# A windowed-attention and depthwise-convolution kernel: convolution bands laid out by transfers, and three changes of order

### Which function is being tuned?

```python
# x: 64 images of 56 x 56 pixels with 192 channels, f32
def _gn(v, G=32, eps=1e-5):               # group norm: 32 groups of 6 channels
    g = v.reshape(B_, H_, W_, G, C_ // G)
    m = jnp.mean(g, axis=(1, 2, 4), keepdims=True)
    s = jnp.var(g, axis=(1, 2, 4), keepdims=True)
    return ((g - m) / jnp.sqrt(s + eps)).reshape(v.shape)

def _L0_conv_ref(x, ...):                 # windows of 7x7 shifted by 3, 6 heads of 32
    qkv = (xw @ qkv_w + qkv_b)            # 192 -> 576
    attn = jnp.einsum('bwihd,bwjhd->bwhij', q * HD ** -0.5, k)
    attn = jax.nn.softmax(attn + bias + mask, axis=-1)
    out = jnp.einsum('bwhij,bwjhd->bwihd', attn, v)
    return out @ proj_w + proj_b

def _L1_conv_ref(x, w, b):                # 3x3, depthwise, 'SAME'
    return jax.lax.conv_general_dilated(x, w, ..., feature_group_count=192) + b

x = x + _L0_conv_ref(_gn(x), ...)
x = x + _L1_conv_ref(_gn(x), ...)
```

### Which lines change?

`make_bands` goes. In its place the matrix is laid out by transfers: GpSimd clears `bands`, its first 96 partitions are copied to a new DRAM tensor `bands_m`, nine transfers of 28 x 64 single elements put each tap on its diagonal there, and one transfer brings the whole back at slot (0, 4). The 32 partitions of the edge and fill rows are written by GpSimd from `taps_t` in slot (0, 3) (`fixed_bands`), and two small transfers clear two of their entries. The fixed rows of `Z4` and of `classes` now take 19 partitions instead of 7. `fold` and `setup_projection` move up to slot (-1, 6), ahead of VectorE's wait for the second image. `make_scales` and `scales_from` move from the start of their slot to its middle, ahead of the second half's scores and bias. On ScalarE both parts of `normalise` come before `evacuate_qk(2)` and before the first tap, while `wrap` and the odd first taps move to the end of the slot.

```diff
@@ -119,7 +119,9 @@
         scales = sb("scales", [128, 2, TAIL])
+        taps_t = scales[:, 1, :]
         centre_tap = sb("centre_tap", [128, HALF])
+        bands_m = nc.dram_tensor("bands_m", [96, TAIL, HALF], f32)
         x1_rows = nc.dram_tensor("x1_rows", [2, RP, TAIL, CP], f32)
...
@@ -429,22 +426,35 @@
-            sp.wait_ge(taps_clear, 1)
-            for dh in range(3):
-                for dw in range(3):
-                    t = 3 * dh + dw
-                    sp.dma_start(place_tap[t:t + 1, 32:160], ident_d[32 * dw + dh:32 * dw + dh + 1, :]).then_inc(taps_loaded, 16)
-            one = ident_d[0:1, 0:1].unsqueeze(2)
-            with nc.allow_non_contiguous_dma(reason="single ones"):
+            def load_bands():
+
+                sp.wait_ge(bands_clear, 1)
+                sp.dma_start(bands_m[:, :, :], bands[0:96, :, :]).then_inc(bands_zeroed, 16)
+
+                with nc.allow_non_contiguous_dma(reason="taps of 64 channels"):
+                    for h in range(2):
+                        sp.dma_start(taps_t[96 + h:114 + h:2, :], convw[0:64, 1, :].rearrange("c t -> t c")).then_inc(taps_loaded, 16)
+                sp.dma_start(taps_t[114:115, :], Z4[127:128, 0, 0:TAIL]).then_inc(taps_loaded, 16)
+                sp.wait_ge(bands_zeroed, 16)
+                flat = bands_m[:, :, :].rearrange("p c m -> (p c m)")
+                wide = TAIL * HALF
                 for t in range(9):
-                    for h in range(2):
-                        v0, v1 = int(t < 3 and h == 0), 3 - int(t > 5 and h == 1)
-                        col = 96 + 2 * (t % 3) + h
-                        sp.dma_start(edge_tap[t:t + 1, v0:v1, col:col + 1],
-                                     one.to_broadcast([1, v1 - v0, 1])).then_inc(taps_loaded, 16)
-                sp.dma_start(edge_tap[9:10, :, 102:103], one.to_broadcast([1, 3, 1])).then_inc(taps_loaded, 16)
-            with nc.allow_non_contiguous_dma(reason="nine taps of 64 channels"):
-                sp.dma_start(taps_t[0:9, :], convw[0:64, 1, :].rearrange("c t -> t c")).then_inc(taps_loaded, 16)
+                    dh, dw = t // 3, t % 3
+                    at = (32 * dw + dh) * wide
+                    dst = flat[at:at + HALF * (wide + 1)].rearrange("(m x) -> m x", x=wide + 1)[:, 0:wide]
+                    dst = dst.rearrange("m (c k) -> m c k", k=HALF)[:, :, 0:1]
+                    src = convw[0:64, 1, t:t + 1].unsqueeze(0).to_broadcast([HALF, TAIL, 1])
+                    with nc.allow_non_contiguous_dma(reason="a tap on the diagonal"):
+                        sp.dma_start(dst, src).then_inc(bands_placed, 16)
+
+            def take_bands():
+                sp.wait_ge(bands_placed, 16 * 9)
+                sp.dma_start(bands[0:96, :, :], bands_m[:, :, :]).then_inc(bands_loaded, 16)
+
+                sp.wait_ge(fixed_rows, 1)
+                with nc.allow_non_contiguous_dma(reason="one row of every channel"):
+                    for p, m in ((96, 0), (109, HALF - 1)):
+                        sp.dma_start(bands[p:p + 5:2, :, m:m + 1], Z4[0:3, 0, 0:TAIL].unsqueeze(2)).then_inc(bands_loaded, 16)
...
@@ -487,11 +495,11 @@
                     sp.wait_ge(rows_clear, 32)
-                    sp.wait_ge(patterns, 16 * 14)
+                    sp.wait_ge(patterns, 16 * 12)
                 buf = chunk_buf(j)
                     sp.wait_ge(resid, 4 * ALL)
-                    sp.dma_start(buf[96:103, :], Z4[96:103, 0, :]).then_inc(arrived, 16)
+                    sp.dma_start(buf[96:115, :], Z4[96:115, 0, :]).then_inc(arrived, 16)
                 elif j >= 2:
@@ -524,6 +532,9 @@
                     clear_rows()
+                    load_bands()
+                if (n, r) == (0, 4):
+                    take_bands()
                 if r == 3 and 1 <= m < IMAGES:
@@ -711,23 +722,11 @@
-            def make_bands():
-
-                pe.wait_ge(taps_loaded, 16 * 29)
-                for b, bank_ in enumerate((psO[:, 0, :], psO[:, 1, :], psR[:, 0, :], psR[:, 1, :])):
-                    for i in range(7):
-                        m = 7 * b + i
-                        cols = slice(i * TAIL, (i + 1) * TAIL)
-                        v = 0 if m == 0 else 2 if m == HALF - 1 else 1
-                        mm(bank_[:, cols], place_tap[:, 32 - m:160 - m], taps_t[:, :], start=True, stop=False)
-                        last = mm(bank_[:, cols], edge_tap[:, v, :], taps_t[:, :], start=False, stop=True)
-                    last.then_inc(band_sums, 1)
-
             def make_scales(n):
                 pe.wait_ge(factors_made, 3 * n + 3)
-                pe.wait_ge(biased, upto(4, n * STRIPS + LAG_SCALES - LAG_SCORES - 1, 4))
-                for i, at in enumerate((0, 102, 96)):
+                pe.wait_ge(biased, upto(4, n * STRIPS + LAG_SCALES - LAG_SCORES, 2))
+                for i, at in enumerate((0, 114, 96)):
                     last = mm(psS[:, 0, SC0:SC0 + TAIL], classes[:, at:at + 128], factors[:, i, :],
@@ -772,12 +771,8 @@
                 p1 = stage(n, r, LAG_PROJ + 1)
-                if (n, r) == (-1, STRIPS - 1):
-                    fold()
-                    make_bands()
                 if (n, r) == (0, 0):
-                    pe.wait_ge(bands_out, 4)
                     pe.wait_ge(w_low, 1)
@@ -791,8 +786,6 @@
                     pe.wait_ge(gn[0], upto(GN_DVE[0], a2[0], 8, IMAGES - 1))
-                if scaled_image(n, r) is not None:
-                    make_scales(scaled_image(n, r))
                 if live(*s):
@@ -809,6 +802,8 @@
                     averages(0, a1[0], 1)
+                    if a1[0] == 0:
+                        fold()
                 if live(*o):
@@ -817,6 +812,8 @@
                     averages(1, p[0], 0)
+                if scaled_image(n, r) is not None:
+                    make_scales(scaled_image(n, r))
                 if live(*s):
@@ -867,12 +864,6 @@
             A(wth[:, :], wf, ACT.Copy).then_inc(w_high, 1)
-            for b, bank_ in enumerate((psO[:, 0, :], psO[:, 1, :], psR[:, 0, :], psR[:, 1, :])):
-
-                act.wait_ge(band_sums, b + 1)
-                A(bands[:, :, 7 * b:7 * b + 7].rearrange("p c m -> p m c"),
-                  bank_[:, 0:7 * TAIL].rearrange("p (m c) -> p m c", m=7), ACT.Copy).then_inc(bands_out, 1)
-
             def normalise(n, r, tl):
@@ -1022,18 +1013,13 @@
                     evacuate_pt(*o, 2)
+                if live(*m):
+                    normalise(*m, 0)
+                    normalise(*m, 1)
+                if live(*b):
+                    evacuate_qk(*b, 2)
                 if streamed(*cm, MAIN_DRAIN) and cm[1] == 0:
                     first_tap(*cm)
-                if live(*m):
-                    normalise(*m, 0)
-                if live(*b):
-                    evacuate_qk(*b, 2)
-                if live(*p) and p[1] % 2:
-                    wrap(p[0], p[1] // 2)
-                if streamed(*cn, MAIN_DRAIN) and cn[1] in (2, 4, 6):
-                    first_tap(*cn)
-                if live(*m):
-                    normalise(*m, 1)
                 if live(*o):
@@ -1047,8 +1033,12 @@
                     split(*m)
+                if live(*p) and p[1] % 2:
+                    wrap(p[0], p[1] // 2)
                 if live(*b):
                     evacuate_v(*b, 1)
+                if streamed(*cn, MAIN_DRAIN) and cn[1] in (2, 4, 6):
+                    first_tap(*cn)
                 if chunk_at(n, r) is not None:
...
@@ -1085,10 +1072,12 @@
                 nc.gpsimd.memset(x1main(b, 54, 1, 0, XW), 0.0)
-            for first, end, value in ((0, 96, 1.0), (96, 198, 0.0), (198, 204, -1.0), (204, 230, 0.0)):
+            for first, end, value in ((0, 96, 1.0), (96, 210, 0.0), (210, 228, -1.0), (228, 242, 0.0)):
                 nc.gpsimd.memset(kt_all[:, 0, first:end], value)
             nc.gpsimd.memset(Z4[:, :, :], 0.0).then_inc(z4_clear, 1)
+            nc.gpsimd.memset(bands[:, :, :], 0.0)
+            nc.gpsimd.memset(taps_t, 0.0).then_inc(bands_clear, 1)
             nc.gpsimd.memset(half[:, :], -0.5).then_inc(pool_ready, 1)
@@ -1106,7 +1095,6 @@
                 pool.wait_ge(folded, 1)
-                pool.wait_ge(band_sums, 4)
                 for b in range(2):
@@ -1147,9 +1135,18 @@
+            def fixed_bands():
+                pool.wait_ge(taps_loaded, 16 * 3)
+                pool.wait_ge(probs, upto(2, 3 - LAG_SCORES, 2))
+                nc.gpsimd.tensor_copy(bands[96:128, :, :],
+                                      taps_t[96:128, :].unsqueeze(2).to_broadcast([32, TAIL, HALF])).then_inc(fixed_rows, 1)
+                pool.wait_ge(fixed_rows, 1)
+
             def multiply_bands(j):
                 pool.wait_ge(scales_out, n + 1)
+                if j == 0:
+                    pool.wait_ge(bands_loaded, 16 * 3)
                 if last_two(j):
@@ -1207,6 +1204,8 @@
                     tables()
+                if (n, r) == (0, 3):
+                    fixed_bands()
...
@@ -1241,7 +1242,7 @@
```

(34 more changed lines are left out.)

### What does the profiler show before the change?

One profiled execution on the slowest core, in us unless ns is written; L12 is line 12 of the kernel. 1 busy time (PEld: TensorE's weight loads), 2 busy tenths in 40 slices (PEclk: granted clock), 3 DMA queues, 4 the chain that ended last, 5 costly groups with the idle time before them and its releaser, 6 DMA issues.

```text
span 1121.1 us, 34013 instructions; the slowest of 8 cores (1105.7 to 1121.1 us)
## 1 busy us (share of the span) xinstructions
PE 973.9 (87%) x14028; PEld 742.8 (66%) x14028; DVE 840.6 (75%) x1609; ACT 738.7 (66%) x1736; POOL 540.1 (48%) x490
## 2 busy tenths in 40 slices
PE   1979999889998999989998999799998999898361
PEld 1957777667776767667775777677776777576231
DVE  3026666669997889968997899878996889688870
ACT  0167787567876777768875787857876787685210
POOL 3044444336545555636554655545554664566140
PEclk9999999889999999989998999989998999898685
DMA  6510131564566254845584456635555455536752
GB/s 161 160 41 2 9 24 15 75 47 38 55 58 116 47 61 51 125 34 69 55 125 56 48 64 55 123 28 64 55 54 49 54 55 56 51 42 57 79 146 68
DMA packets 115394, 72.08 MB, mean 64 GB/s; under 512 B 94992, under 2 KB 103833, under 8 KB 114227
## 3 DMA queue, kind: packets, MB, share of 16 engines
q1 hardware_dynamic: 113911, 68.43, 48.5%
q10 hardware_dynamic: 1328, 1.48, 0.5%
HBM read 42.09 MB, written 27.64 MB: 62 GB/s over the span
## 4 chain that ended last, share of the span: by engine, by line
PE 69%; ACT 10%; DVE 6%; issue 6%; SPq 4%; DMA 2%; POOL 1%; DVEq 0%; ACTq 0%
PE psR L582 27%; PE psO L658 8%; PE psT L638 8%; PE psO L582 7%; PE psS L602 7%; PE psO L711 5%; ACT ym L979 3%; ACT V L935 2%; PE psR L754 2%; SPq L502 1%; DMA Xt<-in_x 1%; PE psS L768 1%; SPq L516 1%; ACT kt L922 1%; DVE ym L1459 1%
## 5 line engine op out<-in xcount | busy, mean ns | idle before, releaser
L1459 DVE SCALAR_TENSOR_TENSOR ym<-x1m,weff,ym 128x784 f32<-128x784 f32 (+1 forms) x248 | 297.2, 1199 | 8.4 <-ACT ym L979 5.7
L1130 POOL TENSOR_TENSOR P<-P,rc 128x588 f32<-128x588 f32 x128 | 187.9, 1468 | 141.4 <-DVE rc L1310 127.7
L1122 POOL TENSOR_TENSOR sT<-sT,mx 128x588 f32<-128x588 f32 x128 | 157.3, 1229 | 159.9 <-DVE mx L1292 159.4
L954 ACT ACTIVATE PT<-psT 128x294 f32<-128x294 f32 x256 | 105.7, 413 | 171.5 <-PE psT L638 166.4
L582 PE MATMUL psR<-xn,wm 128*128 128x400 f32 x384 | 176.5, 541 | 10.1 <-POOL xts L1146 3.8
L935 ACT ACTIVATE V<-psR 64x192 f32<-64x192 f32 x512 | 166.2, 325 | 21.4 <-PE psR L582 7.0
L1146 POOL TENSOR_TENSOR xts<-nt,xts 64x196 fp32r<-64x196 f32 x128 | 82.8, 647 | 190.5 <-ACT xts L902 185.7
L1286 DVE TENSOR_TENSOR sT<-psS,BM 128x294 f32<-128x294 f32 x256 | 106.6, 459 | 70.7 <-PE psS L602 66.7
L658 PE MATMUL psO<-PT,V 128*64 128x49 f32 x3072 | 136.5, 228 | 19.9 <-ACT PT L954 13.3
L658 PEld LDWEIGHTS psO<-PT,V 128*64 128x64 f32 x3072 | 108.4, 137 | 57.0 <-issue 33.4
L638 PE MATMUL psT<-ident,P 128*128 128x128 f32 x768 | 137.1, 288 | 4.2 <-POOL P L1130 3.6
(11 more groups left out here) (136 smaller groups left out, 1840.4 us busy)
## 6 DMA issues: line engine op xcount, KB each, us to landing
Z<-x_rows SPq DMA_DIRECT2D x180, 108.5 KB
Xm<-in_x SPq DMA_DIRECT2D x7, 1568.0 KB, 15.7
out<-ym SPq DMA_DIRECT2D x24, 392.0 KB, 8.9
Xt<-in_x SPq DMA_DIRECT2D x32, 196.0 KB, 14.8
out<-yc SPq DMA_DIRECT2D x224, 21.9 KB
out<-yc SPq DMA_DIRECT2D x224, 2.6 KB
out<-ym SPq DMA_DIRECT2D x7, 420.0 KB, 10.7
x_rows<-x1t SPq DMA_DIRECT2D x24, 108.5 KB
```

Source lines behind the costliest of these rows:

```text
L954: A(PT[:, pair % 2, :].rearrange("p (s i) -> p s i", i=L), src, ACT.Copy).then_inc(pt_out, 1)
L1122: TT(v, v, per_head(mx[:, h, :]), ALU.subtract).then_inc(centred, 1)
L1130: TT(v, v, per_head(rc[:, h, :]), ALU.mult).then_inc(probs, 1)
L1459: v_.scalar_tensor_tensor(out=y, in0=v, scalar=weff[:, 0, tap:tap + 1], in1=y, op0=ALU.mult, op1=ALU.add).then_inc(conv_m, 1)
```

### How long did it take before?

| | before |
|---|---|
| time, median of 3 | 1122.42 us |
| the profiled execution | 1122.94 us, span 1121.1 us |
| TensorE matmul busy | 973.9 us (87%) |
| VectorE busy | 840.6 us (75%) |
| ScalarE busy | 738.7 us (66%) |
| GpSimd busy | 540.1 us (48%) |
| TensorE busy from 320 to 620 us | 277.1 of 300 us, clock 0.97 |
| TensorE busy from 900 to 1121 us | 157.7 of 221 us, clock 0.84 |
| packets of SyncE's DMA queue | 113911, 68.43 MB, 48.5% of 16 engines' span |
| of all packets, under 512 B | 94992 of 115394 |

### What was predicted before the run?

TensorE, busy 87% of the span, was taken to bound the kernel. From 1122 us, 25.6 (start), 21 (scales) and 3 (ScalarE's order) were subtracted, giving 1073; 2 us added for friction made 1075 us, range 1058 to 1105.

### Did it help?

Change in run time: -2.6%.

| | before | after |
|---|---|---|
| time, median | 1121.34 us (1116.97 to 1124.67) | 1101.03 us (1090.22 to 1114.69) |
| ratio to before, 95% interval | | 0.9739 (0.9707 to 0.9771) |
| TensorE matmul busy | 973.9 us | 946.5 us |
| VectorE idle for ScalarE's first tap | 5.7 us | 20.5 us |

The kernel is faster by 2.6%.

The account below looks back on a forecast made before the run.

Parts of the forecast that it names:

- the factor products: TensorE's waits for ScalarE's factors, 4.0 us per image, 28 us over seven images; three quarters counted as saved, 21 us.
- ScalarE's order: TensorE's waits for PT, 8.4 us in 580, may shrink; 3 us of about 16 in the whole run counted.
- the friction of the new transfers: 16,128 single-element packets early on, some 77 us over 16 engines next to an idle queue; 2 us added.
- The start: Without the bands' small matmuls, TensorE's first product starts at about 33.1 and not 58.69 us: 25.6 us saved.
- strongest way to a slower kernel: Single-element packets slow or on few engines, SyncE waiting in slot (0, 4): about 1170 us; slower by over 1%: 0.10.

### Why was the prediction right in direction and off in size?

The forecast was 1075 us in a range of 1058 to 1105; measured were 1101 us as the median of all runs, and 1092 us by the ratio. The direction held. The saving was 29 us and not 46. The terms for the factor products, for ScalarE's order and for the friction of the new transfers were mis-sized, in opposite directions, and the end, which grew, had no term. That the time still fell well inside the range is in part luck: the factor products saved 35 us beyond their term (56 and not 21), which made up for most of what the other steps missed.

**The main cause of the faster kernel is the later place of the factor products.** TensorE sums the scaling factors of the convolution's bands from products of three diagonals that ScalarE writes; half a slot later they have long been written, and TensorE no longer stands waiting for them. The forecast took 4.0 us of wait per image over seven images, three quarters of them regained: 21 us. Measured with ScalarE's order left as before, the products' place took an image from 122.8 to 115.4 us, 7.4 us each, and the stretch from the softmax's first max subtraction in the ninth strip to the last one of the kernel from 850.2 to 794.0 us; with the whole change, which adds ScalarE's new order, it took 808.0. With the products alone put back to the slot's start, the changed kernel went from 0.974 to 1.022 of the time before. What the forecast left out is the clock: after a wait of 4.0 us TensorE had 3.4 us at 0.60 and 4.0 us at 0.50 of full clock, by an estimate 3.4 us more, which the profile before already showed in the stretch behind the wait. And it held back a quarter for VectorE, while no wait for the factors was left from 320 to 900 us.

**The start came 26 us earlier, near the 25.6 us forecast for it, and was mostly lost again.** The forecast was that without the small matmuls the first product would start at 33.1 us; it started at 33.4. The first strip's softmax moved from 69.4 to 43.5 us, but the ninth's from 175.6 to 178.7 us, and to 168 to 170 us in four other kernels with the same transfers. The failed step is the 2 us added "for such friction", with the argument that the nine transfers of single elements that lay out the bands would run beside an idle queue and the bands were wanted only at 240 us. The bands were in time (first used at 260.5 us); what stood behind them in the same queue was not. On core 3 SyncE needed 49.5 us only to issue the nine transfers of 1792 elements, while the DMA engines were 15% busy, and the third image's load left at 123.5 instead of 46.9 us: VectorE waited 30.0 us for it there, none to 21 us on the other cores, and for the first strips' rows 6 to 13 us on each. The forecast's price was for the engines, 77 us of each of the 16; in those 49.5 us each was busy for 0.15 x 49.5 = 7.4 us in the mean. With the nine transfers left out the ninth strip began at 149.7 us and the ratio to before was 0.960 instead of 0.974; with the old matmuls in their place it began at 175.8 us and the ratio was 0.977, not to be told from 0.974. The forecast did name this as its strongest way to a slower kernel, but saw it as packets in flight, with all or nothing of 100 us.

**ScalarE's order was put at 3 us of gain; as a whole it costs about 10 us.** It has two parts that the forecast didn't tell apart. TensorE's waits for the transposed probabilities that ScalarE copies (PT), which were to shrink, did go, from 8.4 us to none between 320 and 900 us on core 3. An image's first tap, moved behind the norm activations and the q and k copies, holds VectorE for 2.7 us, and through the softmax's sums TensorE 2.9 us, with a dip of the clock behind it. With this tap alone put back, an image took 113.3 instead of 116.3 us and the kernel 1058.65 us, a ratio of 0.948. The remaining moves gain, from 0.965 with the whole old order to 0.948.

**The end was taken as unchanged and grew from 89.0 to 99.9 us.** The new layout of the bands has 19 fixed rows where the old one had 7, and the last image's last two chunks copy them ahead of their data. With 7 rows copied the end took 90.3 us, and TensorE's longest wait for these data 6.1 instead of 16.4 us. The Trainium skill, "DMA: Bandwidth & Descriptors", section "Why a DMA increments its semaphore by 16 and not by 1", says that a transfer is spread over the largest number of engines, at most 16, that divides its outermost size, so 7 rows would go to seven engines and 19 rows all to one. The measured 10 us fit that, but they don't tell it from a cost by bytes, 19 rows against 7; which engine carried what is not shown by these traces.

### What carries over to other kernels?

Read the granted clock of the stretch behind a wait of TensorE before pricing it: here removing a wait of 4.0 us was worth 7.4. Work moved off an engine onto a transfer costs its issue time too, and everything behind it in that queue; ask what is the next load there and when it is wanted. When an order is changed in several places at once, follow for each moved instruction who waits for it in order, since one late activation of 1.05 us here cost more than ScalarE's other moves gained.

### What did the runs show of the hardware?

- A transfer of 1792 single elements took SyncE 5.5 us on average to issue on core 3 (49.5 / 9, from 0.8 to 8.3 us each), about 3 ns per element, with the DMA engines at a share of 0.15. On the other cores the nine took 36.3 to 49.9 us. The Trainium skill, "DMA: Bandwidth & Descriptors", section "Rules for kernel authors", says that a strided last dimension comes down to one descriptor per element; this trace agrees, with 131488 packets in SyncE's queue against 113911.
- TensorE's clock read 1.00 in busy stretches and 0.50 in 4 us behind a wait of 4.0 us. The new waits of 2.9 us, once per image, went with a lower mean, 0.57 over the 3.2 us behind one of them; from 320 to 900 us core 3 shows 0.98 and 0.99 in the two stretches after, and 1.00 in both once the tap was back and no wait there was over 0.8 us.
- Two copies of 19 rows of 7.3 KB ahead of other transfers of their queue made TensorE's longest wait for these 16.4 us, and two copies of 7 such rows 6.1 us.
